# A mixture of experts after attention: tokens scattered as whole rows by slot instead of pairs that experts gather by

**Trace summary.** One profiled execution on the slowest core, in us unless ns is written; L12 is line 12 of the kernel. 1 busy time (PEld: TensorE's weight loads), 2 busy tenths in 40 slices (PEclk: granted clock), 3 DMA queues, 4 the chain that ended last, 5 costly groups with the idle time before them and its releaser, 6 DMA issues. The chain is left out here.

```text
span 3064.2 us, 52366 instructions
## 1 busy us (share of the span) xinstructions
PE 2702.1 (88%) x16184; PEld 1723.6 (56%) x16184; DVE 1924.2 (63%) x4823; ACT 1493.4 (49%) x4530; POOL 1458.1 (48%) x1509
## 2 busy tenths in 40 slices
PE   3899999999999999999999999999768787848773
PEld 2566666666666666666666666666434343336552
DVE  5666666666666666666676666666466665646552
ACT  4555555554555555455555555555231221136552
POOL 3445445444544544454454445444115445367773
PEclk9999999999999999999999999999979888879886
DMA  4000000000000000000000000000023112168875
GB/s 158 28 1 15 29 1 1 15 28 1 15 29 1 1 15 28 1 15 28 1 1 15 29 1 1 28 1 1 31 89 110 55 69 96 42 202 232 212 208 140
DMA packets 94656, 151.45 MB, mean 49 GB/s; under 512 B 11045, under 2 KB 45445, under 8 KB 93792
## 3 DMA queue, kind: packets, MB, share of 16 engines
q1 hardware_dynamic: 80016, 128.27, 12.6%
q0 software_dynamic: 14336, 16.19, 3.1%
q10 hardware_dynamic: 80, 4.19, 0.4%
HBM read 117.41 MB, written 44.54 MB: 53 GB/s over the span
## 5 line engine op out<-in xcount | busy, mean ns | idle before, releaser
L384 ACT ACTIVATE prob<-score_ps,neg_max 128x512 f32<-128x512 f32 (+3 forms) x512 | 271.5, 531 | 393.2 <-DVE neg_max L543 334.2
L268 POOL TENSOR_TENSOR parts<-qk,rope 128x640 f32<-128x640 f32 x128 | 197.5, 1543 | 410.6 <-issue 350.2
L740 PE MATMUL score_ps<-kr_t,qr_t 128*128 128x512 f32 (+3 forms) x1024 | 362.2, 445 | 7.8 <-ACT prob L384 7.7
L297 POOL TENSOR_TENSOR decay<-keys 128x512 f32<-128x512 f32 x128 | 134.3, 1049 | 364.8 <-DVE keys L591 364.8
L765 PE MATMUL out_ps<-prob_t,val 128*128 128x512 f32 (+3 forms) x1024 | 298.2, 434 | 9.7 <-ACT prob_t L390 9.7
L551 DVE TENSOR_SCALAR prob<-prob,inv_sum 128x512 f32<-128x512 f32 (+3 forms) x512 | 249.6, 487 | 18.0
L543 DVE TENSOR_REDUCE neg_max<-score_ps 128x1 f32<-128x512 f32 (+3 forms) x512 | 243.1, 485 | 24.3 <-PE score_ps L742 21.1
L765 PEld LDWEIGHTS out_ps<-prob_t,val 128*128 128x128 f32 x1024 | 185.6, 190 | 117.1 <-issue 61.2
L422 ACT ACTIVATE soft<-qk,neg_top 128x128 f32<-128x128 f32 x640 | 247.0, 387 | 5.6 <-DVE neg_top L565 2.1
L598 DVE TENSOR_TENSOR q_dec<-tr_ps,decay 128x512 f32<-128x512 f32 x128 | 88.2, 689 | 228.7 <-ACT decay L438 220.5
L807 PE MATMUL qkv_ps<-wq_high,x_t_high 128*128 128x512 f16 x512 | 195.8, 382 | 15.8 <-DVE wkv_low L491 15.8
(11 more groups left out here) (269 smaller groups left out, 7678.7 us busy)
## 6 DMA issues: line engine op xcount, KB each, us to landing
e_wg<-in_L_ffn_W_gate_dram SPq DMA_DIRECT2D x32, 512.0 KB
e_wu<-in_L_ffn_W_up_dram SPq DMA_DIRECT2D x32, 512.0 KB
e_wd<-in_L_ffn_W_down_dram SPq DMA_DIRECT2D x32, 512.0 KB
x_in<-_attn_hidden_states_dram SPq DMA_DIRECT2D x8, 1024.0 KB, 5.4
x_acc<-_attn_hidden_states_dram SPq DMA_DIRECT2D x8, 1024.0 KB, 5.2
x<-x_acc SPq DMA_DIRECT2D x8, 1024.0 KB, 4.3
r_xb<-x SPq DMA_DIRECT2D x8, 1024.0 KB
r_xr<-x SPq DMA_DIRECT2D x8, 1024.0 KB
```

Of the source, the lines that this page charges most:

```text
L268: nc.gpsimd.tensor_tensor(parts[:, 1, :].rearrange("p (h d) -> p h d", d=HALF), qk[:].rearrange("p (h d) -> p h d", d=HALF), rope[:, i, 1: ...
L297: nc.gpsimd.tensor_tensor(decay[:, 0:NSUB * P].rearrange("p (c s) -> p c s", s=P), mid.to_broadcast([P, NSUB, P]), run.unsqueeze(1).to_bro ...
L384: nc.scalar.activation(prob[:, i % 2, 0:w], score_ps[i % 2][:, 0:w], ACT.Exp, bias=neg_max[:, j:j + 1], accum_out=row_sum[:, j:j + 1]).the ...
L740: nc.tensor.matmul(score_ps[i % 2][:, 0:w], qr_t[p][:, h, i * P:(i + 1) * P], kr_t[p][:, 0:w], start=True, stop=False)
```

**Old kernel.**

- median of 3 runs: 3072.0 us (3070.45 to 3072.77)
- the profiled execution: 3066.36 us, its span 3064.2 us
- TensorE busy: 2702.1 us, 88% of the span
- VectorE busy: 1924.2 us, 63%
- ScalarE busy: 1493.4 us, 49%
- GpSimd busy: 1458.1 us, 48%
- moved by DMA: 151.45 MB, mean 49 GB/s
- experts' weights: 32 loads each of gate, up and down, 512.0 KB each

**Reference program.**

```python
x = x + attn(layernorm(x), Wq, Wk, Wv, Wo)
x = x + ffn(layernorm(x), ...)          # over T = 4096 tokens

# ffn: E = 32 experts, K = 4 picks of a token, NG = 8 groups of which 3 are kept
scores = sigmoid(x @ router_w.T);  sc = scores + e_bias
group_scores = top_k(sc.reshape(T, NG, 4), 2)[0].sum(-1)
masked = where(expert in one of the 3 best groups, sc, 0)
topk_idx = top_k(masked, K)[1]
topk_w = 2.5 * scores[topk_idx] / sum(scores[topk_idx])
# each expert takes its first C = 160 pairs in token order; the rest are dropped
Xp = x[slots_token].reshape(E, C, 512)
Y  = (silu(Xp @ W_gate) * (Xp @ W_up)) @ W_down       # inner width 256
out = zeros(T, 512).at[slots_token].add(Y * slots_w)
shared = (silu(x @ shared_gate.T) * (x @ shared_up.T)) @ shared_down.T
return out + shared
```

**Change tried.** The normalised rows are no longer stored to y. Each row carries 16 further numbers behind its 512 features: its token, its four weights and its four slots. The routing phase scatters such whole rows of 528 numbers to their slots, 16 transfers of 128 rows per sequence; an expert loads its 160 rows in one plain transfer, and GpSimd finds its weight by comparing the four slots with its own. The empty table is written during attention from a constant. The loops of both phases are written out; routing holds three sequences in a ring, normalises on ScalarE two sequences ahead, and places the turns, the counts and the router's products between the shared expert's products. The picks come from VectorE's `max` and `max_index`. Weights of the first five experts are loaded during routing. The adds keep their order.

```diff
+            T, cap = B * SEQ, capacity(B * SEQ)
+            sp.dma_start(rows.rearrange("(e c) n -> e c n", c=cap),
+                         consts["empty"].unsqueeze(0).to_broadcast([E_, cap, ROW])).then_inc(table_cleared, 16)
...
+AT_TOKEN = DM
+AT_WEIGHTS = DM + 1
+AT_SLOTS = AT_WEIGHTS + K
+ROW = DM + 16
+SETS = 5
...
+def load_expert(eng, held, w_gate, w_up, w_down, e):
+
+    n = e % SETS
+    eng.dma_start(held.gate(n), w_gate[e].rearrange("(c p) i -> p c i", p=P)).then_inc(held.up_loaded[n], 16)
+    eng.dma_start(held.up(n), w_up[e].rearrange("(c p) i -> p c i", p=P)).then_inc(held.up_loaded[n], 16)
+    eng.dma_start(held.down(n), w_down[e].rearrange("(c p) d -> p c d", p=P)).then_inc(held.down_loaded[n], 16)
...
-                        pool.indirect_dma_start(pairs_dram, bass.IndirectOffsetOnAxis(ap=sk_i[:, i, k:k + 1], axis=0),
-                                                pair_now[:, i, k, :], None, bounds_check=E_ * cap - 1,
...
+            def scatter(b, some):
+                pool.wait_ge(rest_cleared, RING)
+                pool.wait_ge(token_copied, b + 1)
+                pool.wait_ge(yn_ready, NT * (b + 1))
+                pool.wait_ge(slots_ready, b + 1)
+                for n in some:
+                    i, k = n // K, n % K
+                    pool.indirect_dma_start(rows_dram, bass.IndirectOffsetOnAxis(ap=sk_i[:, i, k:k + 1], axis=0),
+                                            yn[b % RING][:, i, :], None, bounds_check=E_ * cap - 1,
+                                            oob_is_err=False).then_inc(scattered, 16)
...
+            for b in range(B):
+                if b < B - 1:
                     y_low(b + 1)
...
+                copy_tokens(b)
+                h_low(b, 0)
+                scatter(b, range(0, 3))
+                h_low(b, 1)
+                scatter(b, range(3, 9))
+                h_low(b, 2)
+                scatter(b, range(9, 10))
+                h_low(b, 3)
+                scatter(b, range(10, NT * K))
+            pool.wait_ge(scattered, ONE_SCATTER * B)
...
+            def norm(b):
...
+                for i in range(NT):
+                    nc.scalar.activation(yn[b % RING][:, i, 0:DM], xr[b % RING][:, i, :], ACT.Identity,
+                                         scale=rstd[:, i:i + 1], bias=shift[:, i:i + 1]).then_inc(yn_ready, 1)
...
+            for b in range(B):
+                gate_up(b, 0)
+                if b + 1 < B:
                     turn(b + 1)
...
+                if b:
+                    places(b)
+                gate_up(b, 1)
+                if not b:
+                    places(b)
+                if b + 1 < B:
                     logits(b + 1)
...
+                gate_up(b, 2)
+                gate_up(b, 3)
+                pe.wait_ge(h_low_ready, SC * b + 3)
+                pe.wait_ge(h_step, 2 * (SC * b + 2) + 1)
+                down(b, 0, (0, 1, 2))
...
+            def picks(b):
+                for i in range(NT):
+                    ins = nc.vector.max(best[:, i, :], v[:, i, :])
+                step(ins)
+                for i in range(NT):
+                    ins = nc.vector.max_index(at[:, i, :], best[:, i, :], v[:, i, :])
...
-                    pool.indirect_dma_start(xg[n][j][:], None, yf, bass.IndirectOffsetOnAxis(ap=now[n][:, j:j + 1], axis=0),
-                                            bounds_check=T - 1, oob_is_err=False).then_inc(gathered[n], 16)
...
+                sp.dma_start(xg[e % XS][:], rows_dram[e * cap:(e + 1) * cap, :].rearrange("(j p) d -> p j d", p=ct)).then_inc(x_loaded[e % XS], 16)
...
+            def weigh(e):
+                n = e % XS
...
+            for e in range(2):
+                weigh(e)
+            for e in range(E_):
+                if e + 2 < E_:
+                    weigh(e + 2)
+                add(e)
+            pool.wait_ge(added, ONE_ADD * E_)
```

More of the change, by code:

```diff
@@ L983, in routing_phase @@
         first = sb("first", [P, E_])
-        order = sb("order", [P, E_])
+        which = sb("which", [P, E_])
         lower = sb("lower", [P, GROUPS, GROUPS])
[L986 to L989, removed]
+        token = sb("token", [P, T // P])
+        raw = [held.tail_room(n) for n in range(3)]
         turned_w = [[sb(f"w_t{n}_{part}", [P, 4, DM], FP16) for part in ("high", "low")] for n in range(3)]
         sg, su, sd = turned_w
-        xb = sb("xb", [P, NT, DM])
-        xr = sb("xr", [P, NT, DM])
+        xr = [sb(f"xr{n}", [P, NT, DM]) for n in range(RING)]
+        yn = [sb(f"yn{n}", [P, NT, ROW]) for n in range(RING)]
         sig = sb("sig", [P, 2, SEQ])
@@ L997, in routing_phase @@
         h_part = [sb(f"h_{part}", [P, SC, SEQ], FP16) for part in ("high", "low")]
-        yn = sb("yn", [P, NT, DM])
         y_t = sb("y_t", [P, DC, SEQ])
-        y_part = [sb(f"y_{part}", [P, DC, SEQ], FP16) for part in ("high", "low")]
+        y_part = [[sb(f"y{n}_{part}", [P, DC, SEQ], FP16) for part in ("high", "low")] for n in range(2)]
         bn = sb("bn", [P, NT, 6])
@@ L1078, in routing_phase @@
         ALL_LOADS = 16 * 9
[L1080 to L1087, removed]
+        ONE_SCATTER = 16 * NT * K
         block = ctx.enter_context(nc.Block())
@@ L1099, in _ @@
             sp.dma_start(first[:], consts["first"].partition_broadcast(P)).then_inc(loaded, 16)
-            sp.dma_start(order[:], consts["order"].partition_broadcast(P)).then_inc(loaded, 16)
+            sp.dma_start(which[:], consts["which"].partition_broadcast(P)).then_inc(loaded, 16)
             sp.dma_start(lower[:], consts["lower"].partition_broadcast(P)).then_inc(loaded, 16)
             sp.dma_start(token[:], consts["token"]).then_inc(loaded, 16)
-            for to, w in zip(raw, (shared_gate, shared_up, shared_down)):
-                sp.dma_start(to[:], w.rearrange("(r p) n -> p r n", p=P)).then_inc(shared_loaded, 16)
@@ L1105, in _ @@
[L1105 to L1116, removed]
+            sp.dma_start(held.own[:], consts["own"]).then_inc(loaded, 16)
@@ L1134, in y_low @@
                     t = slice(i * P, (i + 1) * P)
[L1135 removed]
+                    if b >= 2:
+                        pool.wait_ge(up_done, SC * (b - 1))
                     pool.wait_ge(y_high_ready, NT * b + i + 1)
[L1137 to L1140 removed]
+                    nc.gpsimd.tensor_tensor(y_part[b % 2][1][:, :, t], y_t[:, :, t], y_part[b % 2][0][:, :, t],
+                                            ALU.subtract).then_inc(y_low_ready, 1)
@@ L1303, in _, with gate_up @@
-            each_sequence(pe, head, sequence)
+            def gate_up(b, f):
+                m = SC * b + f
+                if f < 2:
+                    if b:
+                        pe.wait_ge(summed, NT * b - 1 + f)
+                        pe.wait_ge(h_step, 2 * SC * b)
+                else:
+                    pe.wait_ge(h_step, 2 * (m - 1))
+                pe.wait_ge(y_low_ready, NT * (b + 1))
+                for w, ps, done in ((sg, gate_ps, gate_done), (su, up_ps, up_done)):
+                    for d in range(DC):
+                        for n, (y_, w_) in enumerate(THREE):
+                            ins = nc.tensor.matmul(ps[f % 2][:], w[w_][:, d, f * P:(f + 1) * P], y_part[b % 2][y_][:, d, :],
+                                                   start=(d == 0 and n == 0), stop=(d == DC - 1 and n == 2))
+                    ins.then_inc(done, 1)
@@ new lines, in down @@
+            def down(b, i, chunks):
+                for f in chunks:
+                    for n, (h_, w_) in enumerate(THREE):
+                        ins = nc.tensor.matmul(down_ps[i % 2][:], h_part[h_][:, f, i * P:(i + 1) * P], sd[w_][:, f, :],
+                                               start=(f == 0 and n == 0), stop=(f == SC - 1 and n == 2))
+                if chunks[-1] == SC - 1:
+                    ins.then_inc(down_done, 1)
+            turn(0)
+            logits(0)
+            pe.wait_ge(w_ready, 12)
@@ new lines, in slots, with step @@
+            def slots(b):
+                def step(ins, n):
+                    ins.then_inc(place_step, 1)
+                    dve.wait_ge(place_step, PLACE_STEPS * b + n)
+                dve.wait_ge(places_done, b + 1)
+                if b:
+                    dve.wait_ge(scattered, ONE_SCATTER * b)
+                nc.vector.tensor_scalar(over[:], pos_ps[:], float(cap), FAR, ALU.is_ge, ALU.mult)
+                step(tt(slot[:], pos_ps[:], over_tiles(first[:]), ALU.add), 7)
+                step(tt(slot[:], slot[:], over[:], ALU.add), 8)
+                step(tt(prod[:], hot[:], slot[:].unsqueeze(2).to_broadcast([P, NT, K, E_]), ALU.mult), 9)
+                sk = yn[b % RING][:, :, AT_SLOTS:AT_SLOTS + K]
+                nc.vector.tensor_reduce(sk, prod[:], AX_X, ALU.add).then_inc(slots_step, 1)
+                dve.wait_ge(slots_step, b + 1)
+                nc.vector.tensor_copy(sk_i[:], sk).then_inc(slots_ready, 1)
@@ L1468, in sequence @@
-            def sequence(b, last):
-                group_scores(b)
```

(130 more changed lines are left out.)

691 lines of the change are left out of this document (324 added, 367 removed).

**Forecast.** After attention, TensorE's instruction order was taken to bound the shared-expert stage and GpSimd's chain of accumulating stores the experts. Routing 40, setup 8, boundary 20 and experts 34 sum to 102 us off 3072: 2970 us, range 2915 to 3020.

**After the run.** The kernel now needs 4.8% less time.

The changed kernel takes 2924.82 us (median, 2921.41 to 2928.67) against 3072.38 us: 147.6 us less, a ratio of 0.9519, with a 95% interval from 0.9506 to 0.9531. Its profiled execution took 2931.24 us, span 2929.2 us.

| stretch | before, us | after, us | difference |
|---|---|---|---|
| last store of attention to the first shared-expert product | 2211.5 to 2258.6: 47.1 | 2211.4 to 2268.0: 56.6 | +9.5 |
| first to last shared-expert product | to 2680.9: 422.3 | to 2601.3: 333.3 | -89.0 |
| to the experts' first turned row | to 2720.1: 39.2 | to 2611.1: 9.8 | -29.4 |
| to the issue of the last add | to 3032.0: 311.9 | to 2897.1: 286.0 | -25.9 |
| copy to the output | 32.2 | 32.1 | -0.1 |

The account below looks back on a forecast made before the run.

Parts of the forecast that it names:

- The term of 40 us for routing: Shared-expert stage: all 13.9 us of waits for normalised rows and about half of 25.5 and 23.5 us go, about 40 us.
- I keep the granted clock as it is: TensorE's granted clock was taken as unchanged by the new order, with no gain counted for it.
- Normalising ahead: Routing: normalising a sequence ahead removes TensorE's 13.9 us of idle time for normalised rows entirely.
- Setup: Setup ahead of the routing loop: loses perhaps 8 us.
- Boundary: TensorE's 31.7 us wait before the experts' first transposes falls to 12 us, with weights in SBUF and no table: 20 us gained.
- Experts: Expert stage: gather issue and small GpSimd steps, all but the new weight arithmetic, leave the chain of adds: 34 us.
- The added traffic: Routing: 16 scatters, 4.3 MB per sequence, take 16 us at 271 GB/s, inside its 50 us; 50 us at an unloaded add's price.
- slow case: Routing: scatters passing singly at 5.5 us hold each of eight sequences at 88 us, not 50: 3314 us; slower given 0.07.

**Why the prediction was right, and where its steps were off.**

The forecast was 2970 us, 2915 to 3020 us, a gain of 102 us; the kernel takes 2924.8 us, a gain of 147.6 us. Direction and range held. The range was wide enough, 157 us at its lower end, for a sum whose largest term, routing, was less than half of what it measured: its terms were 40 + 8 + 20 + 34 us, and the profiled spans give 89.0 - 9.5 + 29.4 + 25.9. That the total fell in owes something to luck, as setup went the other way.

**Main cause: the shared-expert stage (first to last shared-expert product), 89.0 of the 135.0 us between the profiled spans, mostly because GpSimd no longer issues its 16 scatters of a sequence in one unbroken row of 20 us.** The changed code sets groups of 3, 6, 1 and 6 between GpSimd's other work. With the row put back into the changed kernel, with the same bytes and all else kept but a second buffer for the slot numbers, the kernel took 2991.7 us, 66.9 us more, and the stage 399.3 us in place of 333.3. From the other side: the old kernel with its loop written out and the four picks from VectorE's `max` and `max_index`, but with one scatter of 16, had a stage of 326.0 us where 16 gave 389.9, and TensorE's issue stalls fell from 37.3 to 2.8 us. Towards the end of such a row TensorE stood in the middle of a group of products, where its program waits for no semaphore, and its signals to ScalarE and VectorE came late: 4.5 to 9.7 us behind the ends of products and turns at the row put back. What holds the signals back, and what TensorE lacks in its own stalls, is not shown. Loading of instructions hardly explains the stalls, since in the kernel before only eight packets of instructions were moved from 2250 to 2720 us and the stalls come in every sequence. It was not tried whether the row's length or its place in the sequence does it.

**The term of 40 us for routing** added pieces of TensorE's waits: all of 13.9 us for normalised rows, about half of 25.5 us of issue and 23.5 us for turned tiles. It took issue time for something that a better order would half hide. It did not ask what ran on GpSimd then: the row of scatters. All of the issue time went, 36.1 us with its smaller rows, and the wait for turned tiles fell to 9.0 us. TensorE's waits in the stage sum to 83.1 us before and 30.3 us after; the other 36 of the 89.0 us are, by subtraction, products that ran at a higher clock. Writing out the loop, which could have been another reason, left 37.1 us of stalls and saved about 6 us. The Trainium skill, in Runtime: NRT & Kernel Launch under "Instruction fetch mechanics", says that a taken branch whose target lies outside the pages already held breaks sequential prefetch, and counts it among the reasons for full unrolling. In this case the loop's share was small: 36.1 us of stalls with it and 37.1 us without.

**"I keep the granted clock as it is"** was the second error. In the steady part of routing the clock rose from between 0.83 and 0.91 to between 0.97 and 1.00, and its mean over the stage from 0.87 to 0.96. Pauses and clock go together: with one more wait of TensorE per sequence in the changed kernel, 35.2 us of added waiting cost 51.8 us of the stage. In the kernel before, a window of 4 us behind each of two pauses in a sequence ran at 0.50, the lower of the two levels, 1.2 GHz. The Trainium skill, in TensorE: Matmul & The Clock Gate under "Part 1: The HAM clock gate", states that the throttled clock is the default and activity releases it. The rows at the pauses agree, with 0.50 behind them; the last section has a fall to 0.64 without a pause.

**Normalising ahead** was to take the 13.9 us of waits for normalised rows. They went, but the order was not needed for most of it: with the picks from `max` and `max_index` alone, in the old order with its loop written out, that wait fell from 10.9 to 1.7 us, the wait for the sums from 8.4 us to none, and the kernel from 3065.7 to 3037.6 us. The prediction gave VectorE's shorter picks no term. With the old four rounds of maximum and mask put back into the changed kernel it took 2974.7 us, 49.9 us more. These numbers do not add: the row and the rounds, each put back alone, cost 66.9 and 49.9 us, more than the stage's 89.0 us together, and the picks gave 28.1 us in the old kernel. Separate shares of the remaining order and of the ScalarE normalisation were not run. The old order with the new picks and one scatter of 16 had a stage of 326.0 us, under the changed kernel's 333.3, so there may be little left for them; that kernel leaves out 15 scatters.

**Setup**, forecast 8 us shorter, became 9.5 us longer. VectorE waited 11.7 us for the last small constant, which was queued behind the shared weights, and TensorE 26.6 us in place of 16.4 us for what VectorE made of the constants. This is read from the trace; no run put the constants first.

**Boundary**, forecast 20 us, gave 29.4 us: from the last shared product to the first turned row of an expert 9.8 us in place of 39.2. The forecast argued with the pair table's last scatters, its load and the gathers. The scatters were most of it: in the old kernel with the new picks, leaving out 15 of 16 scatters alone took the stretch from 39.3 to 16.8 us. The changed kernel issues its last scatter 4 us ahead of the last shared product, where the old one did so 26 us behind it.

**Experts**, forecast 34 us by taking GpSimd's gather steps out of the chain of adds, gave 25.9 us in the two profiled executions (311.9 to 286.0 us). Three other kernels with the same expert code, those with the added wait, the four rounds and the row put back, took 278.5 to 281.4 us, by which it is 30 to 33 us, near the forecast. The mechanism is not shown. Writing out the loops gave 3.1 us in the old kernel. The changed kernel also brings the weights of five experts in during routing, so that 27 loads of each matrix remain in this stretch where 31 were, which may have as large a part. The new floor may be DMA, busy 92 to 100% from 2650 to 2850 us; this was not tried by a run.

**The added traffic** was judged right: 4.3 MB per sequence hide behind the products. Scattering 64 bytes of each row in place of 2,112 left the kernel at 2922.6 us, 2.2 us less, within its spread. The forecast's slow case, scatters that pass one by one at a loaded add's price, did not occur: they were issued 1.28 us apart in a group. Its price was misread besides. An expert's 160 rows go out in two adds, and the 3.91 us belong to one of 80 rows, so scaled to 128 rows it is 6.3 us in place of 3.1, and 100 us a sequence in place of 50.

**What to carry to other kernels.**

When an engine stalls on issue, or several wait for nothing that the page names, look at what GpSimd issues at that time: try breaking a long row of indirect transfers into groups between its other work before counting their bytes. Price a TensorE pause at more than its length, since the granted clock falls behind it (1.5 times its length here). Judge a bundled change by undoing single parts in the new kernel and by adding them to the old one; where the two differ, the parts depend on each other.

**What the runs showed of the hardware that was not expected.**

An unbroken row of 16 indirect issues of 128 rows, 1.28 us from one to the next, held back TensorE's signals to the other engines by up to 9.8 us, and with them ScalarE and VectorE, while with groups of up to six no signal was over 0.9 us late: 66.9 us in a kernel of 2924.8. The signals of ScalarE, VectorE and GpSimd were not late. The size of a row did not matter, 64 or 2,112 bytes, when the issues came in groups.

The granted clock also fell where TensorE was not idle. In the changed kernel 32 router products of 32 columns came ahead of the next shared products, which then took 0.63 us in place of 0.38 (TensorE's timeline; start, length). No wait stands between 2411 and 2424 us, and the window behind the router's products ran at 0.64 (columns as in the windows above):

```profile
2416.34 4.02 PE L1342 MATMUL r_lg_ps<-r_rw_t,r_y_t 128*128 128x32 f32 x32
...
2420.58 0.63 PE L1370 MATMUL r_gate_ps<-r_y_high,r_w_t_low 128*128 128x512 f16 x1
...
2423.02 0.38 PE L1370 MATMUL r_gate_ps<-r_y_high,r_w_t_low 128*128 128x512 f16 x1
```

```profile
2420.00:2424.00 4.00, 4.00 (x14) 1.70 (x15) 3.58 (x17) 2.81 (x5) 2.27 (x3) 0.64 0.02 3
```
